# Two large expert layers: expert outputs scaled and added to per-token sums in DRAM inside the expert loop, with the shared expert moved into the choosing stage

**Trace summary.** How to read it: one execution, slowest core, us unless ns; L and a number is a source line. 1 busy time by engine, 2 the same in 40 slices (tenths; PEclk the granted TensorE clock), 3 DMA queues, 4 the chain that set the end, 5 groups by cost and what they waited for, 6 DMA issues and landing times. The chain is left out here.

```text
span 3018.0 us, 53927 instructions
## 1 busy us (share of the span) xinstructions
PE 2389.5 (79%) x17192; PEld 2047.0 (68%) x17192; DVE 1930.1 (64%) x3934; ACT 1468.0 (49%) x2727; POOL 1381.8 (46%) x1376
## 2 busy tenths in 40 slices
PE   6975679512999976569999999999999207999964
PEld 5863358412999953358887887887887207999932
DVE  5544456462777754558886886886786545777744
ACT  4322234212777730147775775775775205777700
POOL 0000000075767657335543453454451475767766
PEclk9985589756999987779999999999999558999987
DMA  8144200024777763100000000000000126777733
GB/s 329 72 88 62 39 1 1 13 102 135 248 249 248 250 190 99 57 15 0 0 1 1 0 0 1 0 0 1 1 0 1 60 103 199 250 248 248 229 115 110
DMA packets 143185, 284.06 MB, mean 94 GB/s; under 512 B 24224, under 2 KB 69088, under 8 KB 142944
## 3 DMA queue, kind: packets, MB, share of 16 engines
q1 hardware_dynamic: 124640, 232.17, 24.7%
q0 software_dynamic: 18432, 50.36, 5.3%
HBM read 173.39 MB, written 109.05 MB: 94 GB/s over the span
## 5 line engine op out<-in xcount | busy, mean ns | idle before, releaser
L2118 DVE TENSOR_REDUCE att_top<-low 128x1 f32<-128x1024 f32 x256 | 312.0, 1219 | 164.9 <-PE low L1904 164.7
L2045 ACT CAST att_turned_hi<-high 128x512 fp32r<-128x512 f32 x512 | 277.5, 590 | 240.2 <-PE high L1914 235.6
L2161 DVE TENSOR_TENSOR att_turned_lo<-high,att_turned_hi 128x512 fp32r<-128x512 f32 x512 | 327.7, 682 | 1.7 <-ACT att_turned_hi L2045 1.7
L2088 POOL TENSOR_TENSOR att_raw<-att_raw,att_cos 128x512 f32<-128x512 f32 x64 | 82.0, 1282 | 496.9 <-ACT att_raw L2020 496.9
L2024 ACT ACTIVATE att_probs<-low,att_bias 128x1024 f32<-128x1024 f32 x256 | 286.0, 1117 | 28.3 <-DVE att_bias L2120 20.0
L1914 PE MATMUL high<-ident,att_probs 128*128 128x128 f32 x2048 | 275.0, 275 | 0.1
L1914 PEld LDWEIGHTS high<-ident,att_probs 128*128 128x128 f32 x2048 | 233.3, 141 | 54.2 <-issue 14.2
L1925 PE MATMUL high<-att_turned_hi,mla_latent 128*128 128x512 f32 x512 | 218.2, 426 | 1.1 <-DVE att_turned_lo L2161 1.1
L1904 PE MATMUL low<-mla_keys_hi,att_query_hi 128*128 128x512 f32 x512 | 207.3, 405 | 10.0 <-POOL att_query_lo L2092 5.3
L1925 PE MATMUL high<-att_turned_lo,mla_latent 128*128 128x512 f32 x512 | 203.0, 397 | 0.0
L1904 PE MATMUL low<-mla_keys_hi,att_query_lo 128*128 128x512 f32 x512 | 202.8, 396 | 0.0
(11 more groups left out here) (451 smaller groups left out, 7184.2 us busy)
## 6 DMA issues: line engine op xcount, KB each, us to landing
slots_x<-zero SPq DMA_DIRECT2D x64, 384.0 KB, 3.9
moe_a_e_x<-slots_x SPq DMA_DIRECT2D x64, 384.0 KB, 3.4
slots_y<-moe_a_e_y SPq DMA_DIRECT2D x64, 384.0 KB, 2.5
moe_b_e_x<-slots_x SPq DMA_DIRECT2D x64, 384.0 KB, 3.4
slots_y<-moe_b_e_y SPq DMA_DIRECT2D x64, 384.0 KB, 2.5
moe_a_e_w<-in_l_gate_up SPq DMA_DIRECT2D x64, 368.0 KB, 3.6
moe_b_e_w<-in_l_gate_up SPq DMA_DIRECT2D x64, 368.0 KB, 3.6
moe_a_e_rows<-in_l_down SPq DMA_DIRECT2D x64, 128.0 KB, 2.1
```

The lines of the kernel that those rows point to most:

```text
L2045: act.copy(turned_hi[par][:, 4 * q:4 * q + 4, j * P:(j + 1) * P], B[4 + q][:, :].rearrange("p (c k) -> p c k", k=P)).then_inc(hi_done[q], 1)
L2088: pool.tensor_tensor(raw[:, :], raw[:, :], cos[:, at], ALU.mult)
L2118: dve.tensor_reduce(top[:, j % 2:j % 2 + 1], core.scores[j % 2][:, :], AX, ALU.max).then_inc(top_done, 1)
L2161: dve.tensor_tensor(turned_lo[par][rows], B[4 + q][:, :].rearrange("p (c k) -> p c k", k=P), turned_hi[par][rows].bitcast(F32), ALU.subtra ...
```

**Starting point.**

- time, median of 2 runs: 3030.4 us (3029.18 to 3031.62)
- profiled execution: its own time, its span: 3019.82 us, 3018.0 us
- busy over the span: PE 79%, DVE 64%, ACT 49%, POOL 46%
- HBM traffic: 173.39 MB read, 109.05 MB written
- scatters of moe_b, start and end: about 2370 and 2497 us
- first gather of moe_b's combining block to the end of the span: about 2877 to 3018 us

**Reference program.**

```python
def _L1_ffn_ref(hidden_states, gate_w, w_gate, w_up, w_down, sh_gate, sh_up, sh_down):
    x = hidden_states.reshape(-1, D)             # N = 2048 tokens, D = 256, E = 64 experts, F = 176
    C = CAP_FACTOR * ((A + E - 1) // E)          # A = N * 6 choices; C = 384 slots for each expert
    scores = jax.nn.softmax(x @ gate_w.T, axis=-1)
    topk_w, topk_idx = jax.lax.top_k(scores, TOP_K)          # TOP_K = 6
    topk_w = topk_w / (topk_w.sum(-1, keepdims=True) + 1e-20)
    ...
    buf = jnp.zeros((E, C, D), x.dtype).at[se, pos_c].add(jnp.where(valid[:, None], x[st], jnp.zeros((), x.dtype)))
    g = jnp.einsum('ecd,efd->ecf', buf, w_gate)
    u = jnp.einsum('ecd,efd->ecf', buf, w_up)
    eo = jnp.einsum('ecf,edf->ecd', jax.nn.silu(g) * u, w_down)
    gathered = eo[se, pos_c] * (sw * valid.astype(sw.dtype))[:, None]
    y = jnp.zeros_like(x).at[st].add(gathered).reshape(B, S, D)
    return y + _shared_swiglu(hidden_states, sh_gate, sh_up, sh_down)     # a dense expert, F = 352

x = x + 0.5 * _L1_ffn_ref(_layernorm(x, axis=-1), ...)
```

**Patch.** The scattered slot row grows from 256 to 260 numbers: the token's number and its weight (share) travel with it. Unused slots hold a token number out of bounds. The expert loop scales its output rows by that share and POOL adds them, with three indirect transfers per expert that add in DRAM, to one of two per-token sums (even and odd experts). slots_y and the gathers are gone; the combining block loads the two sums and adds them to X. The sums are zeroed at the start of the kernel. The shared expert is computed in the choosing block, whose loop over the groups is unrolled; ACT writes six copies of each token row there. On DVE the softmax over 64 scores becomes one over the six chosen ones. In the expert loop POOL's two subtractions (w_lo, rows_lo) move to DVE. Smaller edits: the small expert layer's two-way softmax uses Tanh and its PE order shifts by one step; the attention's row maximum is negated in its reduction, with the scale folded into the rotation tables.

```diff
 SLOTS = E1 * CAP
+ROW = D + 4
+AT, SHARE = D, D + 1
+NO_ROW = 1.0e6
 SHARED = [(0, 128), (128, 128), (256, 96)]
+
+FIRST_ROW = {"moe_a": 8192, "moe_b": 0}
 
 NH, NOPE, ROPE, RANK, VD = 16, 64, 64, 64, 64
 SM_SCALE = (NOPE + ROPE) ** -0.5
...
+        self.slots_x = nc.dram_tensor("slots_x", [SLOTS, ROW], F32).ap()
+        self.sums = {n: [nc.dram_tensor(f"{n}_sum{i}", [TOKENS, D], F32).ap() for i in range(2)] for n in FIRST_ROW}
         self.cleared = ctx.enter_context(nc.semaphore("cleared"))
...
-        sp.dma_start(view[bass.ds(e, 1), :, :].rearrange("a p n -> (a p) n"), core.zero[:, :]).then_inc(core.cleared, 16)
+        sp.dma_start(view[bass.ds(e, 1), :, :].rearrange("a p n -> (a p) n"),
+                     core.zero[:, :, :].rearrange("p j d -> p (j d)")).then_inc(core.cleared, 16)
+    for sums in core.sums.values():
+        for s in sums:
+            sp.dma_start(s.rearrange("(p t) d -> p t d", p=P), core.zero[:, 0:1, 0:D].to_broadcast([P, TILES, D])
+                         ).then_inc(core.cleared, 16)
 
 
...
@@ -876,40 +887,40 @@
 def big_moe_stage(core, name, absorbed=None, final=False):
 
 
-    nc = core.nc
-    with ExitStack() as ctx:
-        weight = ctx.enter_context(nc.sbuf_tensor(f"{name}_weight", [P, TILES, K1], F32))
-        slot = ctx.enter_context(nc.sbuf_tensor(f"{name}_slot", [P, TILES, K1], U32))
-        xt = ctx.enter_context(nc.sbuf_tensor(f"{name}_xt", [P, DK, TOKENS], F32))
-        big_moe_route(core, name, weight, slot, xt)
-        big_moe_experts(core, name)
-        big_moe_combine(core, name, weight, slot, xt, absorbed, final)
-
-
-def big_moe_route(core, name, weight, slot, xt):
+    big_moe_route(core, name)
+    big_moe_experts(core, name)
+    big_moe_combine(core, name, absorbed, final)
+
+
+def big_moe_route(core, name):
...
-        slot_now = [sb(f"slot_now{i}", [P, GT * K1], U32) for i in range(2)]
+        slot_now = two("slot_now", [P, GT * K1], U32)
+        out_rows = two("out_rows", [P, GT, K1, ROW])
...
+            shared.tensor_start(pe)
+            for g in range(GROUPS):
                 scores(g)
                 places(g)
-                if not last_group:
-                    norm.tensor(pe, g + 1, [(slots_done, g + 1)], 1 - par)
-
-            norm.tensor(pe, 0)
-            pe.wait_ge(weights_in, 48)
-            pe.wait_ge(consts, 2)
-            over_buffered_groups(pe, group)
+                shared.gate_up(pe, g, 0)
+                shared.gate_up(pe, g, 1)
+                if g + 1 < GROUPS:
+                    norm.tensor(pe, g + 1, [(score_done, g + 1), (routing, ROUTE * g + FIRST + 1)], (g + 1) % 2)
+                shared.gate_up(pe, g, 2)
+                shared.down(pe, g)
...
+            def copies(g):
+                rows_free(act, g)
+                act.wait_ge(norm.xn_done, g + 1)
+                for j in range(GT):
+                    last = act.copy(out_rows[g % 2][:, j, :, 0:D],
+                                    norm.xn[g % 2][:, j, :].unsqueeze(1).to_broadcast([P, K1, D]))
+                last.then_inc(copies_done, 1)
 
             norm.scalar_std(act, 0)
             norm.scalar_copies(act, 0)
-            over_buffered_groups(act, group)
+            for g in range(GROUPS):
+                act.wait_ge(score_mm, g + 1)
+                act.copy(score[:, :, :], B[6][:, 0:GT * E1].rearrange("p (j e) -> p j e", e=E1)).then_inc(score_done, 1)
+                act.wait_ge(routing, ROUTE * g + 3)
+                act.activation(exped[:, :, :], below[:, :, :], ACT.Exp).then_inc(exp_done, 1)
+                if g + 1 < GROUPS:
+                    norm.scalar_std(act, g + 1)
+                copies(g)
+                shared.scalar(act, g, 0)
+                shared.scalar(act, g, 1)
+                if g + 1 < GROUPS:
+                    norm.scalar_copies(act, g + 1, [(score_mm, g + 1)])
+                shared.scalar(act, g, 2)
...
+                wait_apart(dve, score_done, g + 1, core)
                 for j in range(GT):
                     last = dve.max(best[:, j, :], score[:, j, :])
                 s.then(last, apart=core)
                 for j in range(GT):
                     last = dve.max_index(best_at[:, j, :], best[:, j, :], score[:, j, :])
                 s.then(last)
+                s.then(dve.tensor_tensor(below[:, :, :], best[:, :, 0:K1], best[:, :, 0:1].to_broadcast([P, GT, K1]),
+                                         ALU.subtract))
                 s.then(dve.tensor_copy(expert[:, :, :], best_at[:, :, 0:K1]))
-
-                s.then(dve.tensor_reduce(total[:, :, :], best[:, :, 0:K1], AX, ALU.add))
-                s.then(dve.tensor_scalar(total[:, :, :], total[:, :, :], 1e-20, 2.0, ALU.add, ALU.mult))
-                s.then(dve.reciprocal(inverse[:, :, :], total[:, :, :]))
-                dve.tensor_tensor(share[:, :, :], best[:, :, 0:K1], inverse[:, :, :].to_broadcast([P, GT, K1]),
-                                  ALU.mult)
                 for j in range(GT):
                     last = dve.tensor_tensor(hot[:, j, :, :], iota[:, :].unsqueeze(1).to_broadcast([P, K1, E1]),
                                              expert[:, j, :].unsqueeze(2).to_broadcast([P, K1, E1]), ALU.is_equal)
                 s.then(last)
-                with nc.allow_low_precision("sums of ones"):
-                    s.then(dve.tensor_reduce(taken[:, :, :], hot[:, :, :, :].rearrange("p j k e -> p j e k"),
-                                             AX, ALU.add))
+                s.then(dve.tensor_tensor(third[:, :, :, :], hot[:, :, 0:3, :], hot[:, :, 3:6, :], ALU.add))
+                s.then(dve.tensor_tensor(pair[:, :, :], third[:, :, 0, :], third[:, :, 1, :], ALU.add))
+                s.then(dve.tensor_tensor(taken[:, :, :], pair[:, :, :], third[:, :, 2, :], ALU.add))
+                dve.wait_ge(exp_done, g + 1)
+                s.then(dve.tensor_reduce(total[:, :, :], exped[:, :, :], AX, ALU.add))
+                s.then(dve.tensor_scalar(total[:, :, :], total[:, :, :], 1e-20, 2.0, ALU.add, ALU.mult))
+                s.then(dve.reciprocal(inverse[:, :, :], total[:, :, :]))
+                rows_free(dve, g)
+                dve.tensor_tensor(out_rows[g % 2][:, :, :, SHARE], exped[:, :, :],
+                                  inverse[:, :, :].to_broadcast([P, GT, K1]), ALU.mult)
+                s.then(dve.tensor_copy(out_rows[g % 2][:, :, :, AT],
+                                       token[:, GT * g:GT * g + GT].unsqueeze(2).to_broadcast([P, GT, K1])))
                 assert s.n == FIRST
...
+            shared.vector_start(dve)
+            for g in range(GROUPS):
+                choose(g)
+                if g + 1 < GROUPS:
+                    norm.vector_moments(dve, g + 1)
+                locate(g)
+                if g + 1 < GROUPS:
+                    norm.vector_xn(dve, g + 1, [(norm.turned, g), (copies_done, g)] if g else [], (g + 1) % 2)
+                for c in range(shared.NC):
+                    shared.vector_hidden(dve, g, c)
+                shared.vector_add(dve, g)
...
         def _(pool):
-            pool.wait_ge(core.cleared, 16 * E1)
-
-            def group(g, par, nth, last_group):
+            pool.wait_ge(core.cleared, 16 * (E1 + 4))
+            for g in range(GROUPS):
+                pool.wait_ge(copies_done, g + 1)
                 pool.wait_ge(slots_done, g + 1)
                 pool.sem_inc(begun, 1)
                 for j in range(GT):
                     for k in range(K1):
-                        at = slot_now[par][:, j * K1 + k:j * K1 + k + 1]
+                        at = slot_now[g % 2][:, j * K1 + k:j * K1 + k + 1]
                         pool.indirect_dma_start(out=core.slots_x, out_offset=bass.IndirectOffsetOnAxis(ap=at, axis=0),
-                                                in_=norm.xn[par][:, j, :], in_offset=None, bounds_check=SLOTS - 1,
-                                                oob_is_err=False).then_inc(scattered[par], 16)
-
-            over_buffered_groups(pool, group)
+                                                in_=out_rows[g % 2][:, j, k, :], in_offset=None,
+                                                bounds_check=SLOTS - 1, oob_is_err=False
+                                                ).then_inc(scattered[g % 2], 16)
             for par in range(2):
                 pool.wait_ge(scattered[par], 16 * GT * K1 * GROUPS // 2)
...
+        def y_free(eng, par, nth):
+
+
+            if not (isinstance(nth, int) and nth == 1):
+                eng.wait_ge(added[par], 16 * CT * (nth - 1))
 
         @block.sync
         def _(sp):
...
             def output(e, par, nth):
-                act.wait_ge(stored[par], 16 * nth)
+                y_free(act, par, nth)
+                act.wait_ge(now_done, e + 1)
                 act.wait_ge(down_mm, e + 1)
-                act.copy(y[par][:, 0:2, :], B[3][:, :].rearrange("p (j d) -> p j d", d=D)).then_inc(y_act, 1)
+                for j in range(2):
```

(199 more changed lines are left out.)

196 lines of the change are left out of this document (77 added, 119 removed).

**Estimate beforehand.** POOL's gathers bound the combining blocks, its scatters the choosing blocks, PE the expert loop, which becomes a tighter ring. Minus 220 + 78 + 64 - 7 = minus 85 us gave 2945 us, range 2860 to 3060.

**After the run.** Slower: a run takes 2.2% more time than it did.

The changed kernel takes 3095.95 us (median of 2 runs, 3094.53 to 3097.36) against 3030.4 us: 2.2% slower, ratio 1.0216, 95% interval 1.0172 to 1.026. It is slower beyond the interval; whether by more than 2% is open. Its profiled execution spans 3092.6 us against 3018.0 us, 74.6 us more.

The account below looks back on a forecast made before the run.

Parts of the forecast that it names:

- The ring: Expert loop: y ready, three adding transfers, rows_hi, rows_lo, next y and waits make a cycle of about 6.1 us.
- The gather's pace: Expert loop: three adding transfers were priced like the old plain gathers, 3.9 us together.
- The term: Expert loop: 0.5 us more for each of 128 experts, plus 64 us in all.
- strongest way to slower: Expert loop: adding transfers cost 2.1 us each, cycle 8.5 us, plus 370 us, kernel 3250 us; slower overall had chance 0.17.
- The combining blocks: Both lose POOL's 96 gathers and the idle time before them; moe_b's block falls to 27 us; minus 220 us together.
- the 1.3 us that I gave for one gather: Combining block: cost of one POOL gather, given beside 96 of 1.015 us and 140 us with idle time.
- The choosing blocks: Three groups add 13 us each: plus 39 us per layer, 78 together.
- a serial chain: Choosing block: scores, choice, places, gate and up products, next turn, down product; 44 us a group against about 31.
- VectorE in the loop: Expert loop: loses the 1.416 us stall (neighbours about 0.55), gains two subtractions and just fits.
- Small edits: Smaller changes across the kernel give back some 7 us.

**Why the prediction was wrong.**

The forecast was 2945 us, range 2860 to 3060, with 0.62 on faster. The time was 3095.95 us against 3030.4.

**The main cause: a ring in the expert loop, through POOL's place in it.** POOL issues three adding transfers per expert and only then casts the down-projection weights of a later one (rows_hi, their high part). VectorE must subtract with them (rows_lo, the low part) before it reaches the output rows (y), and POOL's next transfers wait for y. The ring took 7.91 us in the timeline where PE needed 5.6 us, and the two loops grew by 305 us. With that one cast on ScalarE and every adding transfer kept, the kernel took 2863.4 us, 233 us less. With the cast left on POOL but put ahead of the transfers, it took 2937.9 us. With the transfers left out, it took 2778.3 us and PE was full again, with VectorE's two added subtractions still in place.

**The ring was forecast, but too short: the step that failed.** I put it at about 6.1 us: three adding transfers at the pace of the old gathers, 3.9 us, the cast 0.62, rows_lo 0.6, the next y 0.5, and 0.5 of waits. The gather's pace was the wrong row for a transfer that adds: from start to start one took 1.86 us, not 1.30. From the first start to the third end they took 5.26 us where I had 3.9: 1.4 of the 1.8 us by which the ring's 7.91 exceeded my 6.1. With a plain store in their place the median duration fell from 1.55 to 0.99 us and the kernel to 2921.7 us, so the add alone cost 174 us. Most of the rest is the pause of 0.83 us between y and the first transfer, for which I had no row and only the 0.5 us of waits. The term was +64 us and measured +305. In the forecast's strongest way to slower an adding transfer cost 2.1 us, the ring took 8.5 us and the kernel 3250 us: the right mechanism, a little too dear, and given too small a chance. The rows of the kernel before held no adding transfer, so the range ought to have run well over 3060.

Given a ring between engines, the sum should also have said what it is worth to open it. With the cast on ScalarE the loop took POOL's own pace, 6.06 us for an expert: three transfers that now take 1.69 us on the mean, with 0.3 us before each. With that edit on top of the change the kernel is 167 us faster than the one before.

**The combining blocks: right.** Both were bound by POOL's 96 gathers, and I took them out with their idle time. Forecast minus 220 us, measured minus 200 (153 to 62 us and 145 to 36 us). (The 1.3 us that I gave for one gather leaves out 14.5 us of waits for VectorE's indices; 140 us over 96 is 1.46. The forecast doesn't hang on it.) moe_b's block came out some 9 us longer than the 27 us forecast, and I had nothing for the transfers that are still to be issued after the last y: four of them, and the loads of the sums start 15.3 us after that y. With the transfers left out they start 2.1 us after it; with plain stores and the cast on ScalarE 15.0 us after it, so the add is not the reason.

**The choosing blocks: wrong.** I forecast plus 39 us per layer, from a serial chain of 44 us for a group in place of the 31 us of POOL's 24 scatters. Measured: minus 2 us per layer. The slots of the four groups came out 30.4 us apart, (2490.0 - 2398.7) / 3, so POOL's scatters still hid the chain: they took 123.1 us from the first start to the last, 122.0 us before. The chain is there, but in the steady part of moe_b it takes 30.7 us, from one group's scores on PE at 2413.91 us to the next at 2444.61: PE waits 7.6 us in it for VectorE's choice and 1.4 us for the shared expert's hidden values, and works the rest. The forecast did not give its 44 us in parts, so which part was too long stays open. The clock is a small piece of it: PE, with 90 us of work in 151 in place of 26 in 153, was granted 0.76 on the mean where it had 0.51, and the matmuls of the scores and of the turn fell from 22.6 to 14.4 us in four groups, 2 of the 14 us per group.

**VectorE in the loop: right.** I said that it loses the stall behind POOL's subtraction and just fits with the two subtractions it takes over. The instruction that took 1.416 us (the low part of the second hidden tile, with both inputs on chip in SBUF) took 0.552 us after, and without the transfers the loop ran at 5.66 us with VectorE 94% busy. The Trainium skill, in "SBUF — State Buffer", section "Who interferes with whom", says that a VectorE operation with both inputs in SBUF contends with a GpSimd operation that reads SBUF, and that the contention is an exclusive lock in which the order of issue decides who blocks. By that rule this stall should go when POOL's subtraction goes; the two traces agree (1.416 to 0.552 us on the mean).

**Small edits: too low.** Forecast minus 7 us, measured minus 26: 13 us before moe_a and 13 us from the attention's start to its end. Which of the edits gave how much was not tried.

Together: -200 - 4 + 305 - 26 = +75, the growth of the span.

**What to carry to other kernels.**

When work moves onto an engine that issues transfers, look for a cycle: does anything it does after issuing gate the engine that makes its next input? If so, the period is the sum around the cycle, however idle each engine looks; here no engine was over 82% busy in the loop. Put the small job that others wait for ahead of the transfers, or on an engine outside the cycle: one cast of 0.62 us, moved, turned 2.2% slower into 5.5% faster on ScalarE, and into 3.0% faster when it only went ahead of the transfers. Once the ring is open, the next bound is the pace of the engine that issues; look for it before counting the gain. And price a transfer that computes by a row of its own kind. Where there is none, let the range hold a dearer one: here it cost about 1.4 times the plain one from start to start.

**What the runs showed of the hardware.**

An indirect transfer of 128 rows of 1 KB that adds in DRAM kept POOL 1.55 us (median), against 0.99 us for the same transfer without the add (means 1.56 and 1.11 us); from start to start within an expert 1.86 against 1.27 to 1.46 us. Issued without a pause, with the cast on ScalarE, the adding transfers took 1.69 us on the mean and started 2.03 us apart. The landing of an adding transfer is slower too. For the tensor of the sums, issue to landing (min/median/max), first the kernel after, then that with the plain store; both lines also count the loads and stores of the same tensor:

```profile
DMA to landing us min/median/max: 4.3/8.0/16.6
```

```profile
DMA to landing us min/median/max: 2.3/3.3/16.1
```

The Trainium skill, in "DMA: Bandwidth & Descriptors", section "Rules for kernel authors", says that an accumulating DMA reads its destination and writes it later with nothing holding the bytes in between, so that the earlier one's semaphore has to be waited for. This kernel does so between the experts that add to the same sum, with one sum for even and one for odd experts. No run here leaves the wait out, so its price is not shown. With the cast on ScalarE, POOL waited 1.2 us in 250 for it. ScalarE waited 19.6 us on the same semaphore (42.4 us in 200 with the cast ahead of the adds), but it waits for another reason, to overwrite the y that the transfer reads, and a plain store would ask for that too.
